# A vision tower on one core: second weights centred once, 64-row spreading, last group in two halves

## The diff under test

The second weights and biases have their row means subtracted once, so that `result` is a plain transpose by the identity. `expand` reads 64 rows of `sel` and `combT` in place of 16 (the rows added are zero in `sel`). The first `expand` moves in front of the last two rounds of sums, the second `up` in front of the first group's loop body, and the router products ahead of the last block's token sums. Transposes and their evictions of later groups move within a group, and in the last block by one place. ScalarE runs a one-element Gelu ahead of the loop, and a second Tanh stands for one VectorE step of the routing. The last group's end is done in two halves, and their final product is VectorE's.

```diff
 XLEN = NM * HALF * V
 CONSTS = 128 + HALF * NF + E + D + 1 + G
-LATE_CONSTS = 128 + MASKS + 128
+LATE_CONSTS = MASKS + 128
 
 
 def constants():
...
         def bank(i, n=1):
             return ps[:, 512 * i:512 * (i + n)]
 
+        def pieces_of(z):
+            return [w for w, piece in enumerate(PIECES) if piece[0] == z]
+
+        def result_bank(w):
+            return bank(7) if w == NG else bank(5)
+
         def part_bank(x, b):
             return bank(sums_bank(x) + b) if x < NQ - 1 else bank(5 + b)
 
...
@@ -254,13 +261,16 @@
                 transposed(i)
             swapped(NG - 1)
 
-            for g in range(NG):
-                sp.wait_ge(s_fin, g + 1)
+            for w, (g, p0, p1) in enumerate(PIECES):
+                if g < NG - 1:
+                    sp.wait_ge(s_fin, w + 1)
+                else:
+                    sp.wait_ge(s_last, w - NG + 2)
                 n0 = g * G % NP
                 for b2 in range(2):
-                    sp.dma_start(out_t[g * G // NP, b2, :, n0:n0 + G, :],
-                                 h[64 * b2:64 * b2 + 64, g * G:(g + 1) * G, :]).then_inc(s_out, 16)
-            sp.wait_ge(s_out, 16 * 2 * NG)
+                    sp.dma_start(out_t[g * G // NP, b2, :, n0 + 2 * p0:n0 + 2 * p1, :],
+                                 h[64 * b2:64 * b2 + 64, g * G + 2 * p0:g * G + 2 * p1, :]).then_inc(s_out, 16)
+            sp.wait_ge(s_out, 16 * 2 * len(PIECES))
 
         @block.gpsimd
         def _(pool):
...
@@ -352,11 +362,13 @@
 
             for n in range(len(BATCHES)):
                 scalars(n)
-            for z in range(NG):
-                pool.wait_ge(s_var2, z + 1)
-                gt(stat[:, INV_OUT, sl(z)], stat[:, VAR_OUT, sl(z)], minus_half, ALU.pow).then_inc(s_istd2, 1)
-                pool.wait_ge(s_istd2, z + 1)
-                gt(h[:, sl(z), :], h[:, sl(z), :], wide(stat[:, INV_OUT, sl(z)]), ALU.mult).then_inc(s_fin, 1)
+            for w, (z, p0, p1) in enumerate(PIECES):
+                t = slice(G * z + 2 * p0, G * z + 2 * p1)
+                pool.wait_ge(s_var2, w + 1)
+                gt(stat[:, INV_OUT, t], stat[:, VAR_OUT, t], minus_half[:, 0:2 * (p1 - p0)], ALU.pow).then_inc(s_istd2, 1)
+                if z < NG - 1:
+                    pool.wait_ge(s_istd2, w + 1)
+                    gt(h[:, t, :], h[:, t, :], wide(stat[:, INV_OUT, t]), ALU.mult).then_inc(s_fin, 1)
 
         @block.tensor
         def _(pe):
...
                 last.then_inc(s_up, 1)
 
 
+            def expand(u):
+                y, i = u // NPAIR, u % NPAIR
+                pe.wait_ge(s_cev, y + 1)
+                if u >= 1:
+                    pe.wait_ge(s_hw, 2 * u)
+                for r in range(2):
+                    rows = slice(64 * r, 64 * r + 64)
+                    last = mm(bank(2 + r), sel[rows, 128 * i:128 * i + 128], combT[rows, y % 2, :], start=True, stop=True)
+                last.then_inc(s_ex, 1)
+
             def beside(q, t):
                 at = t - sums_part_at(q)
                 if at == 0:
@@ -542,11 +564,10 @@
                         token_transposes(0)
                     if t == 21:
                         router_logits(0)
-                    if t == 29:
+                    if t == 30:
                         token_transposes(1)
-                    if t == 30:
+                    if t == PAIRS - 1:
                         combine_transposes(0)
-                    if t == PAIRS - 1:
                         pe.wait_ge(s_pr, NQ * NT - 1)
                         up(0)
 
...
                 t = c % PAIRS
                 crossed = c % 2 == 1
                 of_high, of_low = c // 2 - 1, c // 2 - 1 if crossed else c // 2 - 2
+                if c == NC + 1:
+                    pe.wait_ge(s_pr, NS)
+                    expand(0)
                 if PAIRS < c <= NC:
                     beside((c - 1) // PAIRS, (c - 1) % PAIRS)
                 if c == 1:
...
                 if 0 <= of_high < NC // 2:
                     high_sums(of_high, crossed)
 
-            pe.wait_ge(s_w1r, 64)
-            def expand(u):
-                y, i = u // NPAIR, u % NPAIR
-                pe.wait_ge(s_cev, y + 1)
-                if u >= 1:
-                    pe.wait_ge(s_hw, 2 * u)
-                for r in range(2):
-                    rows = slice(64 * r, 64 * r + 2 * E)
-                    last = mm(bank(2 + r), sel[rows, 128 * i:128 * i + 128], combT[rows, y % 2, :], start=True, stop=True)
-                last.then_inc(s_ex, 1)
+            pe.wait_ge(s_w2c, 1)
 
             def down(u):
                 y, i = u // NPAIR, u % NPAIR
...
 
-            def result(z):
-                pe.wait_ge(s_yev, z + 1)
-                if z >= 1:
+            def result(w):
+                z, p0, p1 = PIECES[w]
+                pe.wait_ge(s_yev, w + 1)
+                if w == NG:
+                    pe.wait_ge(s_centred, NG)
+                elif z >= 1:
                     pe.wait_ge(s_z, z)
                 else:
                     pe.wait_ge(s_spc, 2 * NQ)
                     pe.wait_ge(s_cr, 2 * NQ)
-                for p in range(TP):
-                    last = mm(bank(5)[:, 128 * p:128 * p + 128], yT[:, z % 2, 128 * p:128 * p + 128], centre_of,
-                              start=True, stop=True)
+                for p in range(p0, p1):
+                    last = mm(result_bank(w)[:, 128 * p:128 * p + 128], yT[:, z % 2, 128 * p:128 * p + 128], ident,
+                              is_transpose=True, start=True, stop=True)
                 last.then_inc(s_y, 1)
 
             for g in range(NG + 1):
                 for i in range(NPAIR):
                     u = NPAIR * g + i
+                    if u == 0:
+                        up(1)
+                    if 2 <= u < NPAIR * NG:
+                        up(u)
                     if 1 <= u < NPAIR * NG:
-                        up(u)
-                    if u < NPAIR * NG:
                         expand(u)
                     if 1 <= u <= NPAIR * NG:
                         down(u - 1)
+                    if i == 0 and g + 1 < NG:
+                        router_logits(g + 1)
                     if g == 0 and i < 2:
                         sums_tokens(NQ - 1, i)
-                    if i == 0 and g + 1 < NG:
-                        router_logits(g + 1)
                     if i == 1 and g >= 1:
-                        result(g - 1)
-                    if i == 2 and g + 2 < NG:
-                        token_transposes(g + 2)
+                        for w in pieces_of(g - 1):
+                            result(w)
                     if i == 3 and g + 1 < NG:
                         combine_transposes(g + 1)
+                    if i == 3 and g + 2 < NG:
+                        token_transposes(g + 2)
 
         @block.scalar
...
@@ -720,7 +741,10 @@
 
             def gap_tanh(q):
                 act.wait_ge(s_gap, q + 1)
-                a(rsmall[:, 3, :], rsmall[:, 2, :], ACT.Tanh, scale=0.5).then_inc(s_tanh, 1)
+                if q >= 1:
+                    act.wait_ge(s_route, STEPS * q)
+                a(rsmall[:, 3, :], rsmall[:, 2, :], ACT.Tanh, scale=0.5)
+                a(rsmall[:, 5, :], rsmall[:, 2, :], ACT.Tanh, scale=-0.5).then_inc(s_tanh, 1)
 
             def combine_out(g):
                 act.wait_ge(s_ctr, g + 1)
@@ -728,14 +752,20 @@
                     act.wait_ge(s_dn, 4 * (g - 1))
                 a(combT[:, g % 2, :], bank(6).bitcast(F16)[:, 0:BLK], ACT.Copy).then_inc(s_cev, 1)
...
+                a(yT[:, z % 2, 128 * p0:128 * p1], bank(4)[:, 128 * p0:128 * p1], ACT.Copy).then_inc(s_yev, 1)
+
+            def out_squares(w):
+                z, p0, p1 = PIECES[w]
+                act.wait_ge(s_z, w + 1)
+                a(sq_o[:, 2 * p0:2 * p1, :], h[:, G * z + 2 * p0:G * z + 2 * p1, :], ACT.Square).then_inc(s_osq, 1)
 
             def gelu(u, r):
                 act.wait_ge(s_up, u + 1)
@@ -761,9 +791,8 @@
                         sums_scaled(1, 2 * t - 48, 2 * t - 46)
                     if t == 25:
                         gap_tanh(0)
-                    if t == 30:
-                        transposed_out(1)
-                    if t == 31:
+                    if t == PAIRS - 1:
+                        a(rsmall[:, 7, 0:1], ident[:, 0:1], ACT.Gelu)
                         combine_out(0)
 
...
@@ -790,22 +819,25 @@
                     if u < NPAIR * NG:
                         gelu(u, 0)
                         gelu(u, 1)
+                    if u == 0:
+                        transposed_out(1)
                     if i == 0 and z >= 0:
-                        result_out(z)
-                    if g == 0 and i < 2:
-                        sums_copied(NQ - 1, i)
-                        sums_squared(NQ - 1, i)
+                        for w in pieces_of(z):
+                            result_out(w)
+                    if g == 0 and i in (1, 2):
+                        sums_copied(NQ - 1, i - 1)
```

(88 more changed lines are left out.)

## The program it belongs to

```python
# x (8, 64, 128, 64); h: (8, 1024, 64) tokens
h = _L0_tok_ref(x, L0_tok_W)                 # patches, rfft, @ W.T
h = _layernorm(h + _L0_attn_ref(h), axis=-1) # l2norm, softmax(f f^T) f, blend, l2norm
h = _layernorm(h + _L0_ffn_ref(h, router_w, w1, b1, w2, b2), axis=-1)
# _L0_ffn_ref:
logits = tokens @ router_w.T; probs = softmax(logits); rw, re = top_k(probs, 2); rw /= rw.sum(-1)
combine = zeros.at[arange(N)[:, None], re].set(rw)
out = tokens
for e in range(8):
    h = gelu(tokens @ w1[e] + b1[e]); y = h @ w2[e] + b2[e]
    out = out + combine[:, e:e+1] * y
# _layernorm: (x - mean) / sqrt(var + 1e-5)
```

## Where the time went without the edit

| | |
|---|---|
| time, three runs | 902.75, 908.37 (median), 910.06 us |
| profiled execution | 904.54 us, span 902.7 us, granted clock 0.99 |
| TensorE, matmuls | 870.8 us busy, 96% of the span |
| VectorE | 767.4 us, 85% |
| ScalarE | 650.3 us, 72% |
| GpSimd | 171.4 us, 19% |
| chain that ended last | TensorE 92%, VectorE 3%, DMA 2% |
| `expand` matmuls (L585), 64 of 16x128 on 16x512 | 12.6 us, 392 ns each |
| `up` matmuls (L529), 128 | 37.1 us, 657 ns each |

### One profiled run, no edit

One profiled execution on the slowest core, in us unless ns is written; L12 is line 12 of the kernel. 1 busy time (PEld: TensorE's weight loads), 2 busy tenths in 40 slices (PEclk: granted clock), 3 DMA queues, 4 the chain that ended last, 5 costly groups with the idle time before them and its releaser, 6 DMA issues.

```text
span 902.7 us, 30612 instructions
## 1 busy us (share of the span) xinstructions
PE 870.8 (96%) x13276; PEld 438.0 (49%) x13276; DVE 767.4 (85%) x921; ACT 650.3 (72%) x1260; POOL 171.4 (19%) x184
## 2 busy tenths in 40 slices
PE   3998999999999999999999999999999999899995
PEld 2444455555555555555555555555555555444331
DVE  5244999999899899989998998899899899778983
ACT  0124887888778788878887878778778788567763
POOL 3045500000220000000000000000000899736213
PEclk9899999999999999999999999999999999989998
DMA  9798410000000000000000000000000000000011
GB/s 276 186 286 145 72 37 3 3 2 3 3 3 3 2 3 2 3 3 3 2 3 3 3 3 3 2 3 3 3 2 2 3 2 3 2 0 21 17 24 36
DMA packets 28710, 26.53 MB, mean 29 GB/s; under 512 B 9536, under 2 KB 26176, under 8 KB 28576
## 3 DMA queue, kind: packets, MB, share of 16 engines
q1 hardware_dynamic: 19408, 14.98, 7.4%
q10 hardware_dynamic: 8752, 8.93, 3.8%
q0 software_dynamic: 416, 0.66, 0.4%
HBM read 18.28 MB, written 2.10 MB: 23 GB/s over the span
## 4 chain that ended last, share of the span: by engine, by line
PE 92%; DVE 3%; DMA 2%; ACT 1%; issue 1%; POOL 0%; SPq 0%; POOLq 0%; DVEq 0%; ACTq 0%
PE ps L443 36%; PE ps L460 25%; PE ps L473 12%; PE ps L376 6%; PE ps L529 4%; PE ps L596 3%; DMA ring<-in_x_dram 2%; PE ps L486 2%; DVE ring L879 1%; PE ps L585 1%; PE ps L612 1%; PE ps L507 1%; ACT ring L779 1%; PE ps L498 1%; PE ps L411 1%
## 5 line engine op out<-in xcount | busy, mean ns | idle before, releaser
L879 DVE TENSOR_TENSOR ring<-ring 128x1024 f16<-128x1024 f32 x512 | 602.6, 1227 | 47.2 <-ACT ring L779 46.9
L779 ACT ACTIVATE ring<-ps 128x1024 f32<-128x1024 f32 x512 | 519.3, 1020 | 132.9 <-PE ps L443 132.6
L443 PE MATMUL ps<-big 64*64 64x512 f16 x6144 | 375.2, 376 | 2.2 <-ACT ring L779 2.0
L460 PE MATMUL ps<-ring,fs 64*64 64x512 bf16 x4096 | 274.4, 384 | 0.0
L443 PEld LDWEIGHTS ps<-big 64*64 64x64 f16 x6144 | 171.6, 106 | 164.4 <-ACT ring L779 5.1
L460 PEld LDWEIGHTS ps<-ring,fs 64*64 64x64 f16 x4096 | 116.1, 106 | 109.9
L473 PE MATMUL ps<-ring,fs 64*64 64x512 f16 x2048 | 153.5, 376 | 0.1
L779 ACT ACTIVATION_READ_ACCUMULATOR ring<-ps 128x1 f32 x512 | 101.3, 198 | 0.0
L325 POOL TENSOR_SCALAR stat<-stat 128x16 f32<-128x16 f32 (+2 forms) x4 | 1.9, 466 | 449.7 <-DVE stat L928 449.4
L473 PEld LDWEIGHTS ps<-ring,fs 64*64 64x64 f16 x2048 | 58.4, 107 | 53.2 <-PE ps L460 1.1
L376 PE MATMUL ps<-ring,weff 128*128 128x512 f32 x128 | 61.1, 636 | 8.8 <-DMA ring<-in_x_dram 8.6
(11 more groups left out here) (135 smaller groups left out, 461.6 us busy)
## 6 DMA issues: line engine op xcount, KB each, us to landing
ring<-in_x_dram ACTq DMA_DIRECT2D x8, 1024.0 KB, 14.8
ring<-in_x_dram SPq DMA_DIRECT2D x8, 1024.0 KB, 13.3
big<-big SPq DMA_DIRECT2D x16, 128.0 KB, 2.4
out_dram<-h SPq DMA_DIRECT2D x16, 128.0 KB, 2.4
f<-in_L_tok_W_dram SPq DMA_DIRECT2D x1, 288.0 KB, 4.1
fs<-consts_dram ACTq DMA_DIRECT2D x1, 256.0 KB, 22.4
xedge<-in_x_dram POOLq DMA_DIRECT2D x2, 128.0 KB, 7.2
w1s<-in_L_ffn_w_dram POOLq DMA_DIRECT2D x2, 128.0 KB, 7.5
```

The lines of the kernel that those rows point to most:

```text
L443: last = mm(bank(SLOT_BANK[slot_of(s)] + r)[m:m + 64, :], of_k[r][:, 128 * k + m:128 * k + m + 64], of_q[r][:, q0 + 512 * r:q0 + 512 * r + ...
L460: last = mm(bank(sums_bank(s // NT) + half)[m:m + 64, :], fs[64 * r:64 * r + 64, s % NT, m:m + 64], probs[64 * r:64 * r + 64, s % 8, :].bi ...
L779: a(probs[:, s % 8, :], bank(SLOT_BANK[slot_of(s)], 2), ACT.Exp, accum_out=rowsum[:, s:s + 1]).then_inc(s_pr, 1)
L879: tt(probs_lo[:, s % 8, :], probs[:, s % 8, :], probs[:, s % 8, :].bitcast(BF16)[:, 1:2 * QC:2], ALU.subtract).then_inc(s_lo, 1)
```

## A guess before measuring

TensorE, busy for 96% of the span, was taken to bound the kernel. The terms 1.4 + 5 + 3.8 + 2.4 + 1 - 1.5 = 12.1 us came off 908.4, giving 896 us, range 888 to 903.

## Measured

Change in run time: -1.5%.

The changed kernel took 894.11 us (median; 891.0 to 895.07) against 907.06 us before in the same comparison: a ratio of 0.9854, 95% interval 0.9817 to 0.9892. The profiled execution of it took 891.0 us, with a span of 889.2 us.

A forecast was written before the change was run, and what follows sets the result against it.

The forecast's parts named there:

- The hand-over: From last block to experts: first spreading among the sums, second up and router products in the gap, up three 5 us earlier.
- The last block: At the last block's end, the later token transpose should meet its input ready instead of waiting 1.47 us: about 1.4 us.
- Cheap results and 64-row spreading: In the expert groups: results as transposes save 0.55 us in each of seven groups, 3.8 us; spreading over 64 rows, 1 us.
- the term of minus 1.5 us: In the groups, VectorE has hardly less to do than TensorE, so part of the gains may become waits: minus 1.5 us.
- The end: From the last sum's eviction to the last product: halves and a product on VectorE cut 6.95 to about 4.5, saving 2.4 us.

## Afterwards

### Why the prediction was right in its time, and wrong in the groups

The kernel went from 907.06 to 894.11 us; 896 us were forecast, with 888 to 903 as the range. The sum came out, but not all of its terms, and that it came so close is partly luck: the groups gave 2.3 us less than forecast, the other stages together 1.3 more, and 1.9 us of the gain lie outside what the two profiles place. The main cause of the gain is the hand-over from the last attention block to the expert groups: by the two traces it is 6.2 us shorter (25.85 to 19.69 us), and with it alone put back the kernel took 900.12 us.

- **The hand-over (forecast 5 us, 6.2 measured).** Right, and for the reasons given: the wait of 2.59 us was used and the slow stretch behind it vanished. Counted from the last exponential, the third up, by which the forecast was made, began 5.6 us sooner. A little over half is the slow stretch. In the kernel before, the granted clock was 1.00 until TensorE had sat idle for those 2.59 us, then 0.50 (1.2 GHz) from 790 to 795 us, and an up took 2.08 us in place of 1.13. In the changed kernel it is 1.00 (2.4 GHz) from 775 to 805 us. With the old order put back in the changed kernel the stage took 26.80 us, and with 11 matmuls of no use in the wait 23.07. So there 3.7 us are the clock's, and the remaining 3.4 us, 23.07 against 19.69, are the wait and the order. In the kernel before, whose slow stretch is a little shorter, the same list of work from the token sums to the third up took 8.50 us, against 5.21 with the wait filled: some 3.3 us for the clock. The Trainium skill (TensorE: Matmul & The Clock Gate, Part 1) says that the clock is granted by how busy TensorE has been and knows the two levels 1.2 and 2.4 GHz; the traces agree, with 0.50 behind the wait and 1.00 where it was filled.
- **The last block (forecast 1.4 us, 1.9 measured).** Right: the token transposes, one place later, found their input ready, where they had waited 1.47 us. Attention as a whole went from 693.86 to 691.93 us, and lies between 691.65 and 692.05 us in every kernel with the change. The other 0.5 us are about that scatter; no run moves the transposes alone.
- **Cheap results and 64-row spreading (forecast 3.8 + 1 us, less 1.5 for waits on VectorE; 1.0 measured).** This is the step that failed. The premise, that what TensorE saves behind the last scores comes off the end, did not hold for the changed kernel: a steady group takes 12.77 us before and after. TensorE was busy for all 12.77 us of it before and for 12.02 after: the 0.75 us that it saved turned into waits. Taking each result as a product of twice the instructions again left the group at 12.77 us and the time at 894.44 us.
- **What ate it.** The diff also moves the groups' token transposes to the last pair, right between the transposed routing weights and the next group's first up. That the place itself has a price was missing from the sum. With these transposes and their evictions alone put back, a group took 12.10 us, the groups together 81.88 us in place of 85.63, and the kernel 888.99 us. In the new place the up, the Gelu and VectorE's product behind it start later, and VectorE waits 0.73 us in place of 0.28. The Gelu waits for the up there, not for the evictions, by the profile; no run moves one without the other.
- **A second part of the same cost.** In the changed kernel's steady groups, GpSimd's product begins just ahead of VectorE's scaling of h (846.89 and 847.03 us), and the scaling takes 1.45 us where it took 0.69. With GpSimd's product left out it took 0.69 us and a group 12.53 us: 0.24 us of the 0.67 that the new place costs. By subtraction that leaves 0.43 us for the order alone. The Trainium skill (SBUF — State Buffer, SBUF: two separate sides) says that VectorE, for an operation with two inputs in SBUF, and GpSimd, for one that reads SBUF, share a pair of ports as an exclusive lock, and whoever comes second waits; the two durations agree, in either order: where the scaling came first it took 0.68 us and GpSimd's product 1.28 in place of 1.04.
- **VectorE as the limit (the term of minus 1.5 us).** The sign was right, the reason only in part; no row had given its size. VectorE's work, without the collision, doesn't set 12.77 us, since 12.10 us were reached with all of it: it was busy for 11.60 us of the 12.77 and 11.27 of the 12.1. By the chain that ended last in the changed kernel it is the loop from VectorE's routing weights through TensorE's transposes and up and ScalarE's Gelu back to VectorE. Both runs that shorten this loop shorten the group, by 0.24 and 0.67 us; that nothing else holds it wasn't shown.
- **The end (forecast 2.4 us, 2.0 measured).** Right. From the last bias matmul to the end the stage fell from 10.71 to 8.73 us, and the result as a transpose makes 0.27 us of it, by one profile each. How the rest divides between halves and VectorE's product wasn't measured.
- **What the two savings are worth (forecast 0.55 us a group for the result, 1 us in all for the spreading).** With the token transposes in their old place and each result a product, TensorE's list in a group differs from the kernel before only in the rows that the spreading reads, and it is busy throughout in both: 12.77 us with 16 rows, 12.35 with 64. So the spreading is worth 0.42 us a group, and the groups' stage is 2.57 us shorter (86.58 to 84.01). The cheap result takes a group on to 12.10 and the stage to 81.88 us: 0.25 a group, about half of the forecast, and by then TensorE waits a little (11.99 us busy of 12.11). Together that is 4.7 us, near the 3.8 + 1 of the forecast, with the shares misjudged.

### What to carry to other kernels

Where the clock falls behind a wait, price the wait with the slow stretch behind it: here an idle 2.59 us cost some 3.3 to 3.7 us more. An instruction that is saved on the busiest engine is worth only what the loop through the other engines lets through, and moving work "within a group" is a change of its own: ask what stands behind the new place and which engine waits for it. When a saving doesn't show, compare the time of one steady group in the two traces before looking for a reason, and see whether the engine that was relieved is still busy throughout.

### What the runs showed of the hardware that was not expected

- TensorE went on at 1.00 for a while behind the wait before the clock fell: in the kernel with the hand-over put back the token sums right behind the wait took 1.11 us, as with the wait filled, and the router products that follow took 1.64 in place of 1.02. In the kernel before the fall came sooner: there the token sums already took 1.76 us.
- 11 matmuls whose result nothing reads made the kernel faster, 896.62 against 900.12 us.
- Spreading from 64 rows of weights, 48 of them zero, was faster than from 16: its weights were loaded 0.43 us ahead of its matmuls, while the up still ran, in three of the four pairs of a group, where with 16 rows the load began with the matmuls. Whether that is the reason wasn't tested; in the fourth pair the gain came without it.
- The same pair of operations on VectorE and GpSimd cost VectorE 0.68 or 1.45 us, by which of them began some tenths of a microsecond earlier.
- Start-up, 83.2 to 86.6 us up to the first scores, scatters by more than most of the terms of this change; only stages between marks behind it could be compared from single profiles.
